# Expert weights in five transfers instead of seven, and a reordered start of the expert blocks

## The edit

It has five parts. Each expert is loaded with five transfers: the two halves of W1's last 64 rows become one, and the bias bl is no longer loaded per expert; it goes with the other biases into the split table `eb` and is added by one matmul against a spread owner matrix `own_l`. The gather of block 2 is cut in two and put between block 1's products. The answer tables are made in two parts, on either side of block 2's W2 copies, and block 1's W3 copy stands behind those copies. The end of the routing softmax moves behind the answer tables. The first round of VectorE's loop over blocks is written out ahead of it. SyncE tells of a landed expert before it reads the next two experts' registers, not after.

```diff
 HPH = D // 2 // 16
 SLOTS = 128
 GROUP = 32
-LOAD_DMAS = 7
+LOAD_DMAS, LOADS = 5, 2
 LANES = SLOTS // GROUP
 EPS, EPS_ATTN = 1e-5, 1e-8
 SCORE_BANK = (7, 7, 7, 6, 6, 4)
...
             def into_2(p0, p1, at, n):
                 return ring_2[p0:p1, s2:s2 + 1, at:at + n]
             sp.dma_start(into(0, 128, W1_AT, EHID), at("L0_ffn_W1")[:, 0:128, :].rearrange("o p h -> p o h")).then_inc(loaded, 16)
-            for g in range(2):
-                sp.dma_start(into(g * EMB, (g + 1) * EMB, W1_AT + EHID, HALF),
-                             at("L0_ffn_W1")[:, 128:D, g * HALF:(g + 1) * HALF].rearrange("o p h -> p o h")).then_inc(loaded, 16)
+            sp.dma_start(into(0, 128, W1_AT + EHID, HALF),
+                         at("L0_ffn_W1")[:, 128:D, :].rearrange("o p (g h) -> g (o p) h", g=2)).then_inc(loaded, 16)
             sp.dma_start(into(0, 128, W2_AT, 4 * EHID), at("L0_ffn_W2").rearrange("o (p k) h -> p o (k h)", k=4)).then_inc(loaded, 16)
             before_second()
             sp.dma_start(into_2(0, 128, W3_AT, 4 * BOT), at("L0_ffn_W3").rearrange("o (p k) h -> p o (k h)", k=4)).then_inc(loaded, 16)
             sp.dma_start(into_2(0, BOT, WL_AT, D), at("L0_ffn_Wl").rearrange("o p h -> p o h")).then_inc(loaded, 16)
-            sp.dma_start(into_2(BOT, BOT + 1, WL_AT, D), at("L0_ffn_bl").unsqueeze(1)).then_inc(loaded, 16)
 
         def load_answers(eng, c):
             eng.dma_start(picked_y[c], answers[0:2 * NT, :].rearrange("(k c p) d -> c p k d", k=2, c=NC)[c]).then_inc(s_pk[c], 16)
...
                 sp.wait_ge(s_ld[k % 2], (k // 2 + 1) * 16 * LOAD_DMAS)
                 sp.nop(nofuse=True).then_inc(s_kl, 1)
 
-            def next_pair(k):
+            def next_loads(k):
                 _, found = nc.values_load_multi_w_load_instructions(
-                    load_of[0:1, k:k + 2, :].rearrange("p o t -> p (o t)"), [mybir.EngineType.SP], min_val=0, max_val=E - 1)
-                return found[0:3], found[3:6]
+                    load_of[0:1, k:k + LOADS, :].rearrange("p o t -> p (o t)"), [mybir.EngineType.SP])
+                return [(nc.s_assert_within(found[3 * i], 0, E - 1, skip_runtime_bounds_check_because="an expert's number, worked out as a rank among all experts"),
+                         nc.s_assert_within(found[3 * i + 1], 0, E - 1),
+                         nc.s_assert_within(found[3 * i + 2], 0, E - 1)) for i in range(LOADS)]
 
             for k in range(EARLY):
                 if k == FIRST:
...
             tell_loaded(EARLY - 1)
             sp.wait_ge(s_zd, 16)
             sp.wait_ge(s_sched, 1)
-            pair = next_pair(EARLY)
+            found = next_loads(EARLY)
             for k in range(EARLY, E):
-                expert, spent, spent_2 = pair[(k - EARLY) % 2]
+                expert, spent, spent_2 = found[(k - EARLY) % LOADS]
                 sp.wait_ge(s_w2b, spent)
                 sp.nop(nofuse=True)
                 sp.wait_ge(s_w2e, spent)
...
                     sp.wait_ge(s_wlc, spent_2)
                     sp.nop(nofuse=True)
                 load_expert(sp, expert, k % WBUF, k % WBUF_2, s_ld[k % 2], wl_copied)
-                if (k - EARLY) % 2 == 1 and k + 1 < E:
-                    pair = next_pair(k + 1)
                 if k > EARLY:
                     tell_loaded(k - 1)
+                if (k - EARLY) % LOADS == LOADS - 1 and k + 1 < E:
+                    found = next_loads(k + 1)
             tell_loaded(E - 1)
             stored = sp.value_load(total[0:1, 0:1], min_val=2 * NT // SLOTS, max_val=MAXB)
             sp.wait_ge(s_ys, stored * 16)
...
             for i in range(3):
                 pool.dma_start(eb[i * E:(i + 1) * E, 0:EHID], a["L0_ffn_b2"]).then_inc(s_bl, 16)
                 pool.dma_start(eb[i * E:(i + 1) * E, B3_AT:B1_AT], a["L0_ffn_b3"]).then_inc(s_bl, 16)
-                pool.dma_start(eb[i * E:(i + 1) * E, B1_AT:], a["L0_ffn_b1"]).then_inc(s_bl, 16)
+                pool.dma_start(eb[i * E:(i + 1) * E, B1_AT:BL_AT], a["L0_ffn_b1"]).then_inc(s_bl, 16)
+                pool.dma_start(eb[i * E:(i + 1) * E, BL_AT:], a["L0_ffn_bl"]).then_inc(s_bl, 16)
             for i in range(3):
                 pool.dma_start(tb[:, i:i + 1], column(a[f"L0_tok_b{i}"])).then_inc(s_tw, 16)
             pool.dma_start(bf_bc[:, :], row(a["L0_tok_bf"]).to_broadcast([TC, D])).then_inc(s_tw, 16)
...
                 pool.nop(nofuse=True)
                 pool.wait_ge(s_wl, b1)
                 pool.nop(nofuse=True)
+                pool.tensor_copy(own_l[:, :, :], owner_T[:, bass.ds(at, LANES)].unsqueeze(2).to_broadcast([3 * E, LANES, GROUP]))
                 for j in range(LANES):
                     ins = pool.tensor_copy(work_wl[:, j, :],
-                                           ring_2[0:BOT + 1, bass.ds(found[j], 1), WL_AT:WL_AT + D].rearrange("p o f -> p (o f)"))
+                                           ring_2[0:BOT, bass.ds(found[j], 1), WL_AT:WL_AT + D].rearrange("p o f -> p (o f)"))
                 ins.then_inc(s_wlc, 1)
 
             def set_answers(b1):
...
             pool.wait_ge(s_own_c, 1)
             scatter_tokens(range(NC - 2, NC))
             nb = blocks(pool)
+            spread_owners(2, LANES)
             pool.wait_ge(s_xt, 2)
             pool.wait_ge(s_slot2, 1)
             fetch_wl(1, 0)
-            spread_owners(2, LANES)
             spread_owners(3, 2 * LANES)
             fetch_wl(2, LANES)
             pool.wait_ge(s_ansc, 1)
...
                                              op0=ALU.is_equal, op1=ALU.add).then_inc(s_hs, 1)
 
             find_slots(0)
-            dve.wait_ge(s_ex, 1)
-            link(dve.tensor_reduce(sm[:, :], sc[:, :, 0:E], AX_X, ALU.add))
-            link(dve.reciprocal(sm[:, :], sm[:, :]))
-            link(dve.tensor_tensor(tw[:, :, :], sc[:, :, E:], sm[:, :].unsqueeze(2).to_broadcast([TC, NC, 2]), ALU.mult))
-            link(dve.tensor_tensor(tws[:, :], tw[:, :, 0], tw[:, :, 1], ALU.add))
-            link(dve.tensor_scalar(tws[:, :], tws[:, :], 1e-20, None, ALU.add))
-            link(dve.reciprocal(tws[:, :], tws[:, :]))
-            dve.tensor_tensor(tw[:, :, :], tw[:, :, :], tws[:, :].unsqueeze(2).to_broadcast([TC, NC, 2]), ALU.mult)
+            find_slots(1)
 
             def copy_turned(dst, src, done):
                 for g in range(2):
...
 
             dve.nop(nofuse=True).then_inc(s_w3c, 1)
             dve.nop(nofuse=True).then_inc(s_w2b, 1)
-            nb, most = blocks(dve), blocks_but(dve, 1)
             found = slots(mybir.EngineType.DVE, 0, 2 * LANES)
             await_weights(dve, weights_number(dve, 0))
             fetch_w2(found, None, 0, s_w2d)
+            copy_h1(1)
             fetch_w2(found, None, 1, s_w2b)
-            find_slots(1)
             dve.wait_ge(s_b3, 1)
             dve.tensor_copy(b3_of[:, :], bank[5][0:BOT, 0:TC])
-            copy_h1(1)
             ring_slot(slot_of[0:1, 1, 0:TC], bank[6][0:1, NUMBER * TC:(NUMBER + 1) * TC], WBUF_2, lap_2)
             dve.nop(nofuse=True).then_inc(s_slot2, 1)
-            dve.wait_ge(s_xt, 2)
-            fetch_w3(slots(mybir.EngineType.DVE, 0, LANES, 1))
-            number = weights_number(dve, LANES)
             dve.tensor_scalar(lo_d[:, :, :], dest[:, :, :], SLOTS - 1, None, ALU.bitwise_and)
             link(dve.tensor_scalar(hi_d[:, :, :], dest[:, :, :], SLOTS.bit_length() - 1, None, ALU.logical_shift_right))
             dve.tensor_copy(lo_b[:, :, :], lo_d[:, :, :])
...
                 last = dve.tensor_tensor(in_sb[:, k, :, :], slot_no[:, 0:NSB].unsqueeze(1).to_broadcast([TC, NC, NSB]),
                                          hi_b[:, :, k:k + 1].to_broadcast([TC, NC, NSB]), ALU.is_equal)
             link(last)
-            dve.wait_ge(s_sc, 16 * 2 * NC)
-            for k in range(2):
+
+            def find_answers(k):
                 dve.tensor_scalar(of_token[k][:, :, 0, :], in_sb[:, k, :, :], part[0:TC, 0:1], None, ALU.mult)
                 dve.tensor_tensor(of_token[k][:, :, 1, :], in_sb[:, k, :, :], group_no[:, k, :].unsqueeze(2).to_broadcast([TC, NC, NSB]), ALU.mult)
                 dve.tensor_copy(of_token[k][:, :, 2, :], in_sb[:, k, :, :])
                 dve.tensor_tensor(at_slot[k], slot_no[:, :].unsqueeze(1).to_broadcast([TC, NC, SLOTS]),
                                   lo_b[:, :, k:k + 1].to_broadcast([TC, NC, SLOTS]), ALU.is_equal).then_inc(s_at, 1)
-            await_weights(dve, number)
+
+            find_answers(0)
+            await_weights(dve, weights_number(dve, LANES))
             fetch_w2(found[LANES:], 1, 0, s_w2d)
             fetch_w2(found[LANES:], 1, 1, s_w2b)
+            dve.wait_ge(s_xt, 2)
+            fetch_w3(slots(mybir.EngineType.DVE, 0, LANES, 1))
             dve.wait_ge(s_ans, 1)
+            copy_h2(1)
+            copy_h1(2)
+            dve.wait_ge(s_sc, 16 * 2 * NC)
+            find_answers(1)
+            found = slots(mybir.EngineType.DVE, 2 * LANES, LANES)
+            dve.wait_ge(s_ans, 2)
```

(92 more changed lines are left out.)

## The computation

```python
scores = softmax(xt @ gate_w.T)
topk_w, topk_idx = top_k(scores, 2)
topk_w = topk_w / (topk_w.sum(-1) + 1e-20)
h = gelu(xt @ W1[e] + b1[e])        # 192 -> 512
h = gelu(h @ W2[e] + b2[e])         # 512 -> 512
z = h @ W3[e] + b3[e]               # 512 -> 64
out = z @ Wl[e] + bl[e]             # 64 -> 192
y = sum of the two chosen out, times topk_w
```

## Baseline

| | before |
|---|---|
| median of 3 runs | 301.11 us |
| profiled execution | 300.38 us |
| its span | 298.7 us |
| TensorE matmul busy | 245.1 us (82%) |
| VectorE busy | 190.6 us (64%) |
| ScalarE busy | 144.8 us (48%) |
| GpSimd busy | 121.3 us (41%) |
| HBM read, written | 57.23 MB, 4.67 MB |
| chain that ended last | PE 35%, SyncE's queue work 25%, DVE 19%, issue 11% |

### One profiled run, no edit

How to read it: one execution, slowest core, us unless ns; L and a number is a source line. 1 busy time by engine, 2 the same in 40 slices (tenths; PEclk the granted TensorE clock), 3 DMA queues, 4 the chain that set the end, 5 groups by cost and what they waited for, 6 DMA issues and landing times.

```text
span 298.7 us, 7862 instructions
## 1 busy us (share of the span) xinstructions
PE 245.1 (82%) x2184; PEld 146.9 (49%) x2184; DVE 190.6 (64%) x558; ACT 144.8 (48%) x302; POOL 121.3 (41%) x218
## 2 busy tenths in 40 slices
PE   1898999997999955939969999999998399599700
PEld 1866777666888844817324334444433144144200
DVE  5799617776245178765957787788784448638206
ACT  2557711434232222470356787877770846675100
POOL 8999203101067930770204433555343015414310
PEclk9999999997599995885979999999999789879965
DMA  2244506999859800218587988988889789791024
GB/s 26 15 117 98 172 2 207 337 356 346 322 200 329 312 35 2 59 52 293 179 287 228 350 296 270 305 280 304 283 257 342 235 298 298 250 302 62 15 72 132
DMA packets 35669, 62.15 MB, mean 208 GB/s; under 512 B 9920, under 2 KB 26480, under 8 KB 31552
## 3 DMA queue, kind: packets, MB, share of 16 engines
q1 hardware_dynamic: 30240, 55.06, 56.0%
q0 software_dynamic: 2912, 5.14, 6.1%
q10 hardware_dynamic: 2496, 1.72, 2.0%
HBM read 57.23 MB, written 4.67 MB: 207 GB/s over the span
## 4 chain that ended last, share of the span: by engine, by line
PE 35%; SPq 25%; DVE 19%; issue 11%; DMA 3%; ACT 3%; DVEq 2%; POOL 1%; ACTq 0%; POOLq 0%
SPq L347 6%; SPq L309 6%; PE bank L1395 5%; PE bank L1568 4%; PE bank L1404 4%; DVE arena L613 3%; DVE arena L609 3%; SPq L314 3%; SPq L311 3%; SPq L315 2%; DVE arena L878 2%; SPq L313 2%; SPq L307 2%; PE bank L1235 2%; PE bank L1516 2%
## 5 line engine op out<-in xcount | busy, mean ns | idle before, releaser
L878 DVE COPY arena<-arena 128x1024 f32 x84 | 55.5, 730 | 9.6 <-SPq L344 6.1
L1139 ACT COPY arena<-arena 128x768 f32 x56 | 43.8, 833 | 24.7 <-SPq L344 16.6
L515 POOL COPY arena<-ring 65x192 f32 x56 | 32.1, 612 | 58.1 <-PE bank L1600 41.3
L1568 PE MATMUL bank<-arena,an_room 128*32 128x512 f32 x448 | 55.5, 616 | 0.0
L864 DVE COPY an_room<-bank 128x256 f32<-128x256 f32 x56 | 21.0, 418 | 20.4 <-PE bank L1550 18.5
L453 POOL TENSOR_TENSOR r<-var_e,minus_half 96x1 f32<-96x1 f32 (+2 forms) x12 | 7.7, 644 | 49.3 <-DVE var_e L627 46.4
L527 POOL DMA_INDIRECT expert_answers<-by,answer_no x14 | 13.8, 984 | 29.0 <-ACT by L1159 28.2
L1539 PE MATMUL bank<-arena,bxT 128*32 128x512 f32 x112 | 16.7, 668 | 10.8 <-ACT arena L1139 10.2
L1262 PE MATMUL bank<-arena 128*128 128x192 f32 x84 | 20.7, 379 | 4.5 <-ACT arena L1010 2.4
L1568 PEld LDWEIGHTS bank<-arena,an_room 128*32 128x32 f32 x448 | 12.2, 112 | 24.0 <-issue 22.4
L1262 PEld LDWEIGHTS bank<-arena 128*128 128x128 f32 x84 | 15.3, 214 | 8.5 <-ACT arena L1010 3.0
(11 more groups left out here) (302 smaller groups left out, 478.6 us busy)
## 6 DMA issues: line engine op xcount, KB each, us to landing
arena<-in_L_ffn_W_dram SPq DMA_DIRECT2D x32, 1024.0 KB
arena<-in_L_ffn_W_dram SPq DMA_DIRECT2D x32, 256.0 KB
arena<-in_L_ffn_W_dram SPq DMA_DIRECT2D x64, 64.0 KB
ring<-in_L_ffn_W_dram SPq DMA_DIRECT2D x32, 128.0 KB
expert_rows<-arena SPq DMA_DIRECT2D x1, 1920.0 KB, 8.3
ring<-in_L_ffn_Wl_dram SPq DMA_DIRECT2D x32, 48.0 KB
bx<-expert_rows ACTq DMA_DIRECT2D x13, 96.0 KB, 5.3
arena<-in_L_attn_fc_w_dram POOLq DMA_DIRECT2D x2, 576.0 KB, 5.1
```

Source lines behind the costliest of these rows:

```text
L515: ins = pool.tensor_copy(work_wl[:, j, :], ring_2[0:BOT + 1, bass.ds(found[j], 1), WL_AT:WL_AT + D].rearrange("p o f -> p (o f)"))
L878: return dve.tensor_copy(work_w2[:, j, 2 * g:2 * g + 2, :].rearrange("p k f -> p (k f)"), ring[:, bass.ds(found[j], 1), W2_AT + g * 1024:W ...
L1139: return act.copy(work_w1[:, j, :], ring[:, bass.ds(found[j], 1), W1_AT:W2_AT].rearrange("p o f -> p (o f)"))
L1568: ins = pe.matmul(bank[1][lane(j), :], bh1T[:, k, lane(j)], work_w2[:, j, k, :], start=False, stop=(k == 3))
```

## Measured

The edit cost 6.9% of the run time.

The change makes the kernel slower: 322.25 us (median of 10 runs, 320.43 to 323.38) against 301.55 us (10 runs, 299.56 to 303.34); the ratio is 1.0686, interval 1.0651 to 1.0721. The profiled execution has a span of 321.0 us against 298.7.

A forecast was written before the change was run, and what follows sets the result against it. SyncE's issuing was taken to bound the expert stage, then the transfers; about 14 us gained over twenty loads, less 4 us of late start, leaves about 10 us: 290.5 us, range 284 to 297.

The forecast's parts named there:

- the transfers' floor of 5.5 us per expert: Expert stage: after the change transfers become the limit, DMA engines busy 0.89 of 6.2 us, so 5.5 us per expert.
- SyncE bounds the loading, and two issues less take 1.3 us per expert off it: Expert stage: SyncE's issuing sets 6.2 us per expert; dropping two of seven issues cuts its work to 4.9 us.
- The late start: Second late expert's W3 transfer, issued at 143.57, goes out about 4 us later because block 1's W3 copy is moved back.
- Block 1 gets through earlier, but the gain ends at the loader: Block 1 on TensorE: gather no longer waits in a lump, softmax move frees DVE; gains end at loader, no size given.
- The last block's W1 products 10 us forward, to 290.5 us in all: End of expert stage: these products, at 271.89, start about 10 us earlier; what follows is unchanged, giving 290.5 us.
- a load gained 0.43 us and not 0.7: Late expert loads: some 0.7 us gained per load, about 14 us over the twenty behind the second late one.
- The prediction's own counter-case: Expert loads: transfers already at their limit, missing 0.11 unobtainable, 4 us late start stays: 305 us; slower given 0.07.

## Looking back

### Why the prediction was wrong

**The cause.** The change joined two transfers of W1's last 64 rows into one whose source view begins with a dimension of 2. That alone put into the kernel before took it from 300.06 to 318.13 us. In the changed kernel, writing the same single transfer with 128 rows as the first dimension of its source took it from 322.25 to 287.36 us; in that run the halves of a row lie in neighbouring partitions, so the products over those features use other weights, while bytes, issues and work are the same. As far as the trace can show it, the joined transfer ran on two of the sixteen DMA engines: the mean share of busy engines, of which two sixteenths are 0.125, lay at 0.16 or less in 26 of the 180 half microseconds from 160 to 250 us, against three in the kernel before and two with the transfer spread.

**The step that failed: the transfers' floor of 5.5 us per expert.** It was worked out as 0.89, the mean share of the sixteen DMA engines that is busy in the kernel before, times 6.2 us, the time per expert there. That took for granted that the same bytes load the sixteen engines evenly in the new shape. Measured were 14.65 us per round of two experts, 7.3 us for one. The sizes of the issues say how this comes about, as an estimate: 1024 + 256 + 128 + 48 = 1456 KB of an expert, shared evenly by sixteen engines, are 91 KB each, and the 128 KB of the tail come on top of two of them, 64 KB each. Those two carry 155 KB, 1.7 times the others. An engine moved some 21 GB/s in the kernel before (300 GB/s at a share of 0.89) and 23.5 to 25.5 in the stretches at two sixteenths (47 to 51 GB/s over two); at these rates 155 KB take 6.2 to 7.5 us, and the measured 7.3 us lie within. A mean share hides that. The bytes were never the limit: with the transfer spread, the rounds took 11.21 us, 5.6 us per expert, at a DMA share of 0.91, so the floor was nearly right for the transfers as they were meant.

The Trainium skill, page "DMA: Bandwidth & Descriptors", section "Why a DMA increments its semaphore by 16 and not by 1", states that a transfer uses the largest number of engines up to 16 that divides the size of the slowest dimension (other than 1) of both its sides. By that rule 2 and 128 give two engines, and 128 and 128 give sixteen; the shares of 0.12 in the stretches and of 0.91 with the tail spread agree.

**SyncE bounds the loading, and two issues less take 1.3 us per expert off it: true of SyncE, and worth nothing in the changed kernel.** From 148 to 260 us SyncE waited for no landing before the change, and 23.1 us after it. With the transfer spread it also waited 20.6 us there: the time it saves turns into waiting for transfers, which by then are the slower part. In the changed kernel it also stood up to 3.41 us in the W2 issue behind the tail transfer; with the transfer spread that issue took at most 0.51 us. So the slow transfer here also held the engine that issues.

**The late start, put at 4 us, was about 1.3 us.** The W3 issue came 2.1 us later (143.57 to 145.69), the next expert 1.3 us later (148.01 to 149.29), and 1.0 us later with the transfer spread.

**Block 1 gets through earlier, but the gain ends at the loader: so it was in the changed kernel.** Block 2's W1 products began at about 140 us and not 147, and from 240 to 260 us TensorE was then busy 6.49 of 20 us. The granted clock was 0.59 of full speed in that stretch, 0.50 in its first half, in which TensorE had no work at all. The eight W1 products that came behind a later such wait, at 282.22 us, still ran at 0.50 and took 1.94 us, against 0.99 to 1.07 in a busy stretch.

**The last block's W1 products 10 us forward, to 290.5 us in all: near for the kernel that was meant, and partly by luck.** With the single transfer spread they started at 260.26 us, 11.6 us earlier than before, and that kernel took 287.36 us; with two transfers again it took 293.56 us. But the terms of the sum were other ones: a load gained 0.43 us and not 0.7 (rounds of 11.21 us against 12.07), and the late start cost about 1 us and not 4. And the loader was hardly the limit any more. With the transfer spread TensorE ran almost without a wait, 9.2 to 9.8 us from block to block, where the loader had held the last blocks before to 11.0 to 15.0 us; a part of that gain went to the block itself, which takes 0.44 us longer on TensorE than before.

**The prediction's own counter-case had the right place and the wrong mechanism.** It feared that the sixteen engines together had nothing left to give, 305 us. They had (with the transfer spread 0.91 and 318 GB/s, against 0.89 and 300 before); what gave out was, by the reading above, two of them.

### What to carry to other kernels

Before two transfers are joined, look at the first dimension of the source and of the destination of the new one: here a view with a count of 2 in front cost 18 us, far more than a saved issue could give. If the bytes are contiguous, the source can be written as plain rows (here 128 rows of 1 KB), but then the consumer has to fit the order that results, which no run here tried; or leave the two transfers. A mean DMA share of 0.73 on a path that waits for transfers was no slack here: look at stretches of half a microsecond or one, and at how often a share near a few sixteenths comes back, which here pointed to a transfer on a few engines.

### What was not expected of the hardware

The joined tail held up the next issue: up to 3.41 us for the W2 transfer behind it, 0.33 to 0.51 us once it was spread. Why an issue waits there, no run shows.

Two smaller costs of the change showed beside the main cause. The split of the biases on GpSimd grew with the table, from 1088 to 1280 columns; the six steps went from 9.19 us (96.10 to 105.29) to 10.55 us (96.56 to 107.11) and stand on the chain of the kernel after, where the slot numbers came 1.9 us later. In the timeline of GpSimd, after:

```profile
96.56 1.25 POOL L484 CAST eb_bf<-arena 96x1280 bf16<-96x1280 f32 x1
97.89 2.61 POOL L485 TENSOR_TENSOR arena<-arena,eb_bf 96x1280 f32<-96x1280 f32 x1
...
105.87 1.24 POOL L489 CAST eb_bf<-arena 32x1280 bf16<-32x1280 f32 x1
```

And a block takes longer on TensorE. While it waits for nothing, it takes 9.23 us (W1 products at 203.04 and 212.27 in the kernel after, below), where it took 8.79 us before (195.34 and 204.13). The new line, L1614, adds the short product of the bias to each block, and the next one starts 0.18 us behind its start; what else is in the 0.44 us stays open.

```profile
203.04 1.06 PE L1554 MATMUL bank<-arena,bxT 128*32 128x512 f32 x8
...
211.31 0.26 PE L1614 MATMUL bank<-eb_bf,own_l 96*128 96x192 bf16 x1
211.49 0.53 PE L1616 MATMUL bank<-arena,bzT 64*32 64x192 f32 x8
...
212.27 1.07 PE L1554 MATMUL bank<-arena,bxT 128*32 128x512 f32 x8
```

The run with one spread transfer was 6.2 us faster than the run with two, where one issue fewer per expert was thought to give at most 3. With two, the rounds were 0.57 us longer (11.78 against 11.21), and TensorE waited 3.79 and 3.68 us ahead of two of the late blocks, after which their W1 products took 1.87 and 1.94 us; with one it waited 0.47 us once. The last block's W1 products started 6.4 us apart (266.69 and 260.26). Why one issue fewer is worth that much stays open.
